# Attention in units of two heads, with a joint value projection, the output projection behind the next queries and keys, and the queries and keys evicted ahead of the output sums

**Profile.** One profiled execution on the slowest core, in us unless ns is written; L12 is line 12 of the kernel. 1 busy time (PEld: TensorE's weight loads), 2 busy tenths in 40 slices (PEclk: granted clock), 3 DMA queues, 4 the chain that ended last, 5 costly groups with the idle time before them and its releaser, 6 DMA issues. The chain is left out here.

```text
span 1760.6 us, 38292 instructions
## 1 busy us (share of the span) xinstructions
PE 1647.0 (94%) x13186; PEld 1425.7 (81%) x13186; DVE 1123.6 (64%) x2924; ACT 750.7 (43%) x1622; POOL 734.1 (42%) x673
## 2 busy tenths in 40 slices
PE   5799999999999999977679999999999999998797
PEld 1599999999999999963558888888888888887686
DVE  4465566665665566673846666666666666667787
ACT  3334443343444334343424444444444444443664
POOL 2255555555555555562531222222222222227465
PEclk8699999999999999998789999999999999999898
DMA  4200000000000000020001111111111111110001
GB/s 160 113 21 21 19 19 19 19 19 19 19 19 19 19 19 19 4 68 1 21 3 54 45 43 43 43 43 43 43 43 43 44 45 44 44 32 20 1 13 37
DMA packets 41829, 60.21 MB, mean 34 GB/s; under 512 B 6025, under 2 KB 32429, under 8 KB 41521
## 3 DMA queue, kind: packets, MB, share of 16 engines
q1 hardware_dynamic: 41776, 59.54, 11.5%
HBM read 40.64 MB, written 2.10 MB: 24 GB/s over the span
## 5 line engine op out<-in xcount | busy, mean ns | idle before, releaser
L1944 POOL TENSOR_TENSOR c_v<-c_v_raw,c_wv_and_bv 128x512 f32<-128x512 f32 x64 | 81.1, 1267 | 485.5 <-ACT c_v_raw L1773 485.4
L1791 ACT ACTIVATE c_probs<-c_masked_scores,c_minus_max_scaled,rrms 128x256 f32<-128x256 f32 x256 | 150.9, 591 | 105.1 <-DVE c_minus_max_scaled L1894 105.1
L1880 DVE TENSOR_TENSOR c_attnT_lo<-c_ps,c_attnT_hi 128x512 fp32r<-128x512 f32 x64 | 44.3, 692 | 194.4 <-ACT c_attnT_hi L1807 194.4
L103 PE MATMUL a_ps<-a_w_hi,hTh 128*128 128x256 f32 x512 | 150.0, 293 | 8.1 <-POOL a_w_lo L718 8.1
L105 PE MATMUL a_ps<-a_w_hi,hTl 128*128 128x256 f32 x512 | 143.3, 280 | 0.0
L104 PE MATMUL a_ps<-a_w_lo,hTh 128*128 128x256 f32 x512 | 143.2, 280 | 0.0
L643 DVE TENSOR_TENSOR a_k<-a_ps,a_sig_kv 128x512 f32<-128x512 f32 x64 | 44.3, 692 | 148.5 <-ACT a_sig_kv L597 148.5
L597 ACT ACTIVATE a_sig_kv<-a_ps 128x512 f32<-128x512 f32 x128 | 76.6, 599 | 131.4 <-PE a_ps L105 131.4
L1681 PE MATMUL c_ps<-c_kT_wrapped,c_qT 128*64 128x256 f32 x1024 | 125.5, 388 | 1.4 <-DVE c_kT_wrapped L1847 1.4
L1669 PE MATMUL c_ps<-c_wv_and_bv,hTf 128*128 128x128 f32 x1024 | 125.9, 277 | 0.0
L1669 PEld LDWEIGHTS c_ps<-c_wv_and_bv,hTf 128*128 128x128 f32 x1024 | 120.4, 194 | 0.0
(11 more groups left out here) (345 smaller groups left out, 5064.9 us busy)
## 6 DMA issues: line engine op xcount, KB each, us to landing
w_landing<-in_w SPq DMA_DIRECT2D x16, 512.0 KB, 3.1
c_v_from_half<-c_v SPq DMA_DIRECT2D x64, 128.0 KB, 2.2
then_keys_norm_and_first<-in_w SPq DMA_DIRECT2D x16, 384.0 KB, 2.9
c_v_from_half<-c_v SPq DMA_DIRECT2D x64, 96.0 KB, 2.2
then_keys_norm_and_first<-in_wqk SPq DMA_DIRECT2D x2, 2056.0 KB, 10.6
BR<-in_wmod SPq DMA_DIRECT2D x2, 1536.0 KB, 9.7
then_keys_norm_and_first<-in_w_ffn SPq DMA_DIRECT2D x16, 192.0 KB, 2.4
wo_landing<-in_wo SPq DMA_DIRECT2D x16, 128.5 KB, 2.1
```

What stands on the lines that cost most here:

```text
L103: pe.matmul(out, lh, rh, start=start, stop=False)
L1791: act.activation(pr[:, t, :], Sm[:, t, :], ACT.Exp, bias=nmq[:, t:t + 1], scale=rr[:, 2, b * T + t:b * T + t + 1], accum_out=den[:, b % 2, ...
L1944: pool.tensor_tensor(v[:, b % 2], v0[:], bcast(wvb[:, D:D + P], 1, T), ALU.add).then_inc(s_v, 1)
```

**Timings so far.**

| | before |
|---|---|
| time, median of 3 (lowest to highest) | 1759.68 us (1759.68 to 1768.73) |
| profiled execution: its own time, its span | 1762.36 us, 1760.6 us |
| busy share of the span: PE, DVE, ACT, POOL | 94%, 64%, 43%, 42% |
| from 900 to 1510 us (610 us): PE, DVE, ACT, POOL busy | 597.63, 406.83, 268.02, 151.51 us |
| granted TensorE clock, 900 to 1510 us; whole span | 0.99; 0.965 of full |
| DMA share of 16 engines, 900 to 1510 us | 0.16 |

**Reference program.**

```python
q = _rmsnorm(x @ wq.T + bq, gq); k = _rmsnorm(x @ wk.T + bk, gk); v = x @ wv.T + bv
k_sh, v_sh = k[:, idx], v[:, idx]                      # 16 cyclic shifts of the sequence
q_all = jnp.stack([q] + [jnp.roll(q, c, axis=-1) for c in CHANNEL_SHIFTS], axis=0)
scores = jnp.einsum('cblhd,bslhd->blhsc', q_all, k_sh) * scale
attn = jax.nn.softmax(jnp.einsum('blhsc,c->blhs', scores, w_mix[0]), axis=-1)
out = jnp.einsum('blhs,bslhd->blhd', attn, v_sh).reshape(B, L, H * D) @ wo.T + bo
```

**Modification.** Units go over two heads (r = 0, 1) within a batch, and over the four batches within a pair of heads. One value projection multiplies a 128-token tile of the hidden states, in three fp32r passes, by the value weights of both heads side by side (256 columns); half a batch is done per unit, two units ahead. TensorE projects the queries and keys of the next unit before the outputs of the last. VectorE evicts those queries and keys before the output sums. Weights of the two heads are staged one after the other, in the units 6 and 7 of a pair (on GpSimd behind the ternary products in unit 7). Some small unused tiles are put ahead of others in SBUF. The rest follows from that (semaphore counts, DMAs by pair; the bias and gain of the last residual are done tile by tile).

```diff
+    sb("y_lead", [P, 16])
...
+        sp.dma_start(g["land_odd"][:, 0:3 * D], a["w1"][1]).then_inc(s_first, 16)
+        sp.dma_start(g["land_odd"][:, 3 * D:], a["rows1"][1].partition_broadcast(P)).then_inc(s_first, 16)
...
-    wqm = sb("wq_mixed", [P, D])
-    bqm = sb("bq_mixed", [P, 1])
-    wh = sb("w_hi", [P, 2 * D], F32R)
-    wl = sb("w_lo", [P, 2 * D], F32R)
-    wvb = sb("wv_and_bv", [P, D + P])
-    bqk = sb("bq_bk", [P, 2])
+    wqm = sb("wq_mixed", [P, 2, D])
+    bqm = sb("bq_mixed", [P, 2, 1])
+    sb("w_lead", [P, 8])
+    wh = sb("w_hi", [P, 2, 2 * D], F32R)
+    wl = sb("w_lo", [P, 2, 2 * D], F32R)
+    wvh = sb("wv_hi", [P, KT, 2 * P], F32R)
+    wvl = sb("wv_lo", [P, KT, 2 * P], F32R)
+    bv = sb("bv", [P, 2 * P])
+    bqk = sb("bq_bk", [P, 2, 2])
...
-    woh = sb("wo_hi", [P, D], F32R)
-    wol = sb("wo_lo", [P, D], F32R)
+    woh = sb("wo_hi", [P, 2, D], F32R)
+    wol = sb("wo_lo", [P, 2, D], F32R)
...
-    v0 = sb("v_raw", [P, T, P])
-    v = sb("v", [P, 2, T, P])
-    vh = sb("v_from_half", [P, 2, T, P])
+    v0 = sb("v_raw", [P, 2, 2 * P])
+    v, vh = (hTf[:, k, :].rearrange("p (n t d) -> p n t d", n=2, t=T) for k in range(2))
...
+    sb("attnT_lead", [P, 48])
...
-    N = H1
+    N = H1 // 2
     x, BR = g["x"], g["BR"]
-    MIX = 2
+    order = [(b, r) for b in range(B) for r in range(2)]
...
-        def project_v(h, b, u):
-            reach(pe, s_wv, h + 1)
-            reach(pe, s_v0, u)
-            for t in range(T):
-                c = slice(b * S + t * P, b * S + (t + 1) * P)
+        def project_v(p, b, half, k):
+
+            reach(pe, s_wv, 2 * (p + 1))
+            reach(pe, s_v0, k)
+            for i in range(2):
+                c = slice(b * S + (2 * half + i) * P, b * S + (2 * half + i + 1) * P)
                 for kt in range(KT):
-                    mm = pe.matmul(ps[:, bpv, t * P:(t + 1) * P], hTf[:, kt, c], wvb[:, kt * P:(kt + 1) * P],
-                                   start=kt == 0, stop=kt == KT - 1)
+                    mm = three_pass(pe, ps[:, bpv, 2 * i * P:2 * (i + 1) * P], (hTh[:, kt, c], hTl[:, kt, c]),
+                                    (wvh[:, kt, :], wvl[:, kt, :]), kt == 0, kt == KT - 1)
             mm.then_inc(s_pv, 1)
...
-        def step(h, b):
-            u, last = 4 * h + b, is_last(h, N) and b == B - 1
-            hn, bn = (h, b + 1) if b < B - 1 else (h + 1, 0)
+        def step(p, b, r):
+            j = 2 * b + r
+            u, more = 8 * p + j, not is_last(p, N)
             scores(u)
-            if b == MIX and not is_last(h, N):
+            if j in (5, 6) and more:
                 reach(pe, s_yl, u)
-                mix(h + 1)
+                mix(p + 1, j - 5)
+            if j < 7 or more:
+                after = (p, b, 1) if r == 0 else (p, b + 1, 0) if b < B - 1 else (p + 1, 0, 0)
+                project(*after, u + 1, bpq, 0, s_pq, s_q)
+                project(*after, u + 1, bpk, 1, s_pk, s_k)
             if not (isinstance(u, int) and u == 0):
-                project_out(h if b else h - 1, u - 1)
-            if not last:
-                project(hn, bn, u + 1, bpq, 0, s_pq, s_q)
-                project(hn, bn, u + 1, bpk, 1, s_pk, s_k)
+                project_out(p if j else p - 1, 1 - r, u - 1)
             transpose_probs(u)
-            if not last:
-                project_v(hn, bn, u + 1)
-            if b == MIX and not is_last(h, N):
-                reach(pe, s_mixed, h + 2)
-            attend(b, u)
-
-        mix(0)
-        project_v(0, 0, 0)
-        project(0, 0, 0, bpq, 0, s_pq, s_q)
-        project(0, 0, 0, bpk, 1, s_pk, s_k)
-        over(nc.tensor, N, lambda h: [step(h, b) for b in range(B)])
-        project_out(N - 1, 4 * N - 1)
+            if b < B - 1 or more:
+                project_v(p if b < B - 1 else p + 1, (b + 1) % B, r, u + 2)
+            if j in (5, 6) and more:
+                reach(pe, s_mixed, 2 * p + j - 2)
+            attend(p, b, r, u)
+
+        mix(0, 0)
+        project_v(0, 0, 0, 0)
+        project(0, 0, 0, 0, bpq, 0, s_pq, s_q)
+        project(0, 0, 0, 0, bpk, 1, s_pk, s_k)
+        reach(pe, s_mixed, 1)
+        mix(0, 1)
+        project_v(0, 0, 1, 1)
+        reach(pe, s_mixed, 2)
+        over(nc.tensor, N, lambda p: [step(p, b, r) for b, r in order])
+        project_out(N - 1, 1, 8 * N - 1)
...
-        def stage_v(h):
-
-            reach(act, s_wl, 32 * h)
-            reach(act, s_pv, 4 * h)
-            reach(act, s_v, 4 * h)
-            act.copy(wvb[:], land[:, 2 * D:3 * D + P]).then_inc(s_wv, 1)
-
-        def stage(h):
-
+        def stage_v(p):
+
+            reach(act, s_wl, 64 * p)
+            reach(act, s_pv, 8 * p)
+            for r in range(2):
+                act.copy(wvh[:, :, r * P:(r + 1) * P],
+                         land[r][:, 2 * D:3 * D].rearrange("p (k n) -> p k n", k=KT)).then_inc(s_wvh, 1)
+            reach(act, s_v, 8 * p)
+            for r in range(2):
+                act.copy(bv[:, r * P:(r + 1) * P], land[r][:, 3 * D:3 * D + P]).then_inc(s_wvh, 1)
+
+        def stage(p, r):
+
+            h, done = 2 * p + r, 8 * p - 1 + r
             reach(act, s_mixed, h + 1)
-            reach(act, s_pk, 4 * h)
-            act.copy(wh[:, 0:D], wqm[:]).then_inc(s_whi, 1)
-            act.copy(wh[:, D:2 * D], land[:, D:2 * D]).then_inc(s_whi, 1)
-            reach(act, s_q, 4 * h)
-            reach(act, s_k, 4 * h)
-            act.copy(bqk[:, 0:1], bqm[:])
-            act.copy(bqk[:, 1:2], head_col(2, h)).then_inc(s_bqk, 1)
-
-        def v_raw(u):
-            reach(act, s_pv, u + 1)
-            reach(act, s_v, u)
+            reach(act, s_pk, done)
+            act.copy(wh[:, r, 0:D], wqm[:, r]).then_inc(s_whi, 1)
+            act.copy(wh[:, r, D:2 * D], land[r][:, D:2 * D]).then_inc(s_whi, 1)
+            reach(act, s_q, done)
+            reach(act, s_k, done)
+            act.copy(bqk[:, r, 0:1], bqm[:, r])
+            act.copy(bqk[:, r, 1:2], head_col(2, h)).then_inc(s_bqk, 1)
...
-            if b == B - 2 and not is_last(h, N):
-                stage_v(h + 1)
-                stage(h + 1)
+            if j == 5 and more:
+                stage_v(p + 1)
+            if j > 5 and more:
+                stage(p + 1, j - 6)
...
-            if b == MIX and not is_last(h, N):
-                mixed(h + 1)
-            if b == MIX - 1 and not is_last(h, N):
-                scale_rolls(h + 1)
+            if j in (5, 6) and more:
+                mixed(p + 1, j - 5)
+            if j in (4, 5) and more:
+                scale_rolls(p + 1, j - 4)
+            if j < 7 or more:
+                q_out(p if j < 7 else p + 1, 1 - r, u + 1)
+                k_out((b + r) % B, 1 - r, u + 1)
             if not (isinstance(u, int) and u == 0):
-                sum_out((b - 1) % B, u - 1)
-            if b == 2:
-                ternary_compare(h)
+                sum_out(b if r else (b - 1) % B, 1 - r, u - 1)
+            if j % 4 == 2:
+                ternary_compare(2 * p + j // 4)
             reach(dve, s_exp, 4 * u + 4)
             reach(dve, s_acc, 2 * u - 2)
-            dve.reciprocal(rd[:, b % 2, :], den[:, b % 2, :]).then_inc(s_rd, 1)
-            if not last:
-                q_out(h if b < B - 1 else h + 1, (b + 1) % B, u + 1)
-                k_out((b + 1) % B, u + 1)
+            dve.reciprocal(rd[:, r, :], den[:, r, :]).then_inc(s_rd, 1)
             reach(dve, s_attn, u)
             reach(dve, s_tr, 2 * u + 2)
             dve.tensor_copy(pT[:, T:2 * T, :].rearrange("p j n -> p (j n)"), ps[:, bs + 1, :]).then_inc(s_pTd, 1)
...
+        def stage_v(p):
+            for r in range(2):
+                c = slice(r * P, (r + 1) * P)
+                reach(pool, s_wvh, 4 * p + r + 1)
+                pool.tensor_tensor(wvl[:, :, c], land[r][:, 2 * D:3 * D].rearrange("p (k n) -> p k n", k=KT),
+                                   wvh[:, :, c].bitcast(F32), ALU.subtract).then_inc(s_wv, 1)
+
+        def v_out(p, b, r, k):
+            reach(pool, s_v0, k + 1)
+            reach(pool, s_wvh, 4 * (p + 1))
+            reach(pool, s_attn, k - r - 2)
+            pool.tensor_tensor(v[:, b % 2, 2 * r:2 * r + 2], v0[:], bcast(bv[:], 1, 2), ALU.add).then_inc(s_v, 1)
...
+            j = 2 * b + r
+            u, more = 8 * p + j, not is_last(p, N)
+            if b < B - 1 or more:
+                v_out(p if b < B - 1 else p + 1, (b + 1) % B, r, u + 2)
+            if j == 5 and more:
+                stage_v(p + 1)
+            if j % 4 == 3:
+                if j == 7 and more:
+                    reach(pool, s_mix, 2 * p + 4)
+                ternary_weights(2 * p + j // 4)
             if b == 0:
-                reach(pool, s_woh, h + 1)
-                pool.tensor_tensor(wol[:], oland[:], woh[:].bitcast(F32), ALU.subtract).then_inc(s_wo, 1)
-            if b == B - 2 and not is_last(h, N):
-                stage(h + 1)
-            if is_last(h, N):
-                if b == 0:
+                reach(pool, s_woh, 2 * p + r + 1)
```

(215 more changed lines are left out.)

40 lines of the change are left out of this document (16 added, 24 removed).

**After the run.** Change in run time: +1.3%.

The changed kernel takes 1786.22 us (median of 4 runs, 1783.47 to 1787.46) where the kernel before takes 1760.83 us on the same chip. The ratio, taken from the means, is 1.013, 95% interval 1.0108 to 1.0153: slower by 1.3%, clear of noise (the medians lie 1.4% apart). The forecast was 1772 us with a range of 1752 to 1786 us: the right side, but only about half the size, and the time lies just over the range.

The account below looks back on a forecast made before the run. The prediction took TensorE to set the pace, busy 597.63 of 610 us from 900 to 1510 us. About 38 us saved against about 50 us added made it 12 us slower, 1772 us, range 1752 to 1786 us.

Parts of the forecast that it names:

- The new order frees TensorE of 0.39 us behind the scores: Output projection behind the scores waits 0.39 us for attended values' low part; queries and keys would not: 49 units, 19 us saved.
- The joint value projection saves: Value projection on TensorE, 1.79 us per unit, would take 1.53 us as twelve 256-column matmuls: 0.3 us less, 64 times, 19 us.
- The comparison stops TensorE: VectorE's 1.68 us ternary comparison, ahead of the transposed probabilities' copy, would stop TensorE about 1.4 us, 16 times, 22 us added.
- The second head's weights come 3.4 us late: GpSmd's weights behind the ternary products would reach TensorE at 4.9 us, wanted at 1.5 us: 3.4 us, 7 times, 24 us.
- The first head's weights come 0.4 us late: First head's weights would reach TensorE 0.4 us late, 7 times, adding 3 us.
- The start costs 1 to 2 us: The start would cost 1 to 2 us more.

**Why the forecast had the right side and half the size.**

The change is 1.3% slower because two pieces of work on other engines stand in the wrong place of in-order programs once TensorE and VectorE run in the new order. VectorE does the ternary comparison ahead of the copy that TensorE waits for, and GpSimd makes the second head's weights behind the ternary products. With the comparison behind the copy alone the kernel took 1756.39 us, with the weights first alone 1753.63 us, with both 1727.49 us, 2.1% faster than the kernel before (1764.81 us beside these three). The changed kernel took 1786.22 us, beside 1760.83 us. With the old order put back and the two pieces left where they are it took 1748.26 us (beside 1763.45 us): the waits are there too, but shorter.

Point by point. Below, a plain unit is one batch of one head without a mix or a comparison, and the attention phase is the time from its first scores to the next phase.

- *The new order frees TensorE of 0.39 us behind the scores in 49 units, 19 us.* This is the step that failed. It read 0.39 us of idle time as a wait for VectorE's low part of the attended values. The time is the same with the output projection behind the scores, the channel mix or the queries: 1.88 us from the scores to the next weight load. With both moves the new order is no faster than the old one (1727.49 against 1724.03 us). The trace of the kernel before could have said so. The load at 1200.88 us follows that low part by 0.4 us, and the profile gives "issue", and no engine, as what ended the idle time:

```profile
1199.78 0.69 DVE L1880 TENSOR_TENSOR c_attnT_lo<-c_ps,c_attnT_hi 128x512 fp32r<-128x512 f32 x1 [3.12 <-ACT c_attnT_hi L1807]
```

With the scores computed over 128 stationary columns instead of two halves of 64 (other scores than the task's) the gap of a plain unit vanished, and 0.2 us ahead of the scores with it. The Trainium skill (TensorEngine Tiling (Array Packing), Key Properties) states it in one line: "Changing tiling mode (not just tile) drains the TensorE". The trace agrees in that both gaps went with the halves; the plain unit became 0.30 us shorter by it. That run also has eight matmuls where there were sixteen, so it shows that the gaps belong to the half-width scores, and not which property of theirs makes them.
- *The joint value projection saves 0.26 us per unit, counted as 0.3, 19 us.* Between the starts of matmuls it takes 1.50 us where it took 1.79, so this term was nearly right by itself (between weight loads the difference is 0.38 us). The price came from the output projection, whose 1.53 us included a first matmul of 0.22 us where the others take 0.12. But the plain unit became 0.46 us shorter, 29 us in all, and 0.51 us with the old order put back. Of what the other groups gave, no part was isolated.
- *The comparison stops TensorE for 1.4 us, 16 times, 22 us.* Right in mechanism and nearly in size: 1.54 us in 15 units, 4.3 us in the last, 27 us. Moving it behind the copy shortened the attention phase by 24.4 us.
- *The second head's weights come 3.4 us late, 7 times, 24 us.* They are ready at 4.83 us, as forecast, but what they hold back would not have started at 1.5 us but at 1.88, so each wait is 3.0 us. Behind three of the seven TensorE's clock was granted at half speed for some 3.4 us, 1.6 us more each. Together 26 us; making them first shortened the phase by 25.0 us.
- *The first head's weights come 0.4 us late, 3 us.* They cost 0.03 to 0.13 us each, as they come within the gap that is there anyway.
- *The start costs 1 to 2 us.* Too little: the first unit takes 14.3 us, where it took 9.3. From the last TensorE instruction of the phase ahead to the second unit's scores it is 30.2 us where it was 26.2, 4 us more.
- *Not in the sum.* The last unit with a comparison took 16.75 us in the kernel before. VectorE's small operations ran there beside GpSimd's operations for the last residual and took longer, the comparison took 4.78 us (1609.97 to 1614.75) and not 1.68, and TensorE waited 4.6 us for the copy behind it:

```profile
1610.70 2.36 POOL L1986 TENSOR_TENSOR x<-x,acc 128x1024 f32<-128x1024 f32 x1
1610.75 2.33 DVE L1870 TENSOR_SCALAR c_t_scales<-c_t_scales 128x6 bf16<-128x6 bf16 x1
```

With the residual spread over the units and the comparison behind the copy that unit takes 10.16 us, which saves 6 us beyond the gain of a plain unit; how much of that each of the two brings was not measured. The channel mixes save 2 us more: 14 units of 10.95 us, 0.66 us over a plain unit, for 15 of 11.50, 0.75 us over one.

The waits in the attention phase come to 52.9 us, and without them it is 31.1 us shorter than before: 21.8 us slower. Put in the forecast's terms, with the start counted as a cost, about 58 us stand against 37 where the forecast had 50 against 38. So the saved side was right by luck: the 19 us of the gap were not there, and 10 us more in the plain unit, 6 us in the last one and 2 us of mixes stood in for them. The side of the slowdown was forecast for the right reason, the two waits.

The profiled spans differ by 21.1 us, the medians by 25.4 us: the profiled execution was the fastest of the four. A share of this difference may be that the clock falls behind more of the waits in other executions (five of seven in one profile with the waits in place), but that was not counted in them.

**What to carry to other kernels.**

Before a group on the bounding engine is moved to take away a wait, look at what the profile names as its releaser, when that releaser was done, and whether the gap is the same behind every occurrence: here a fixed gap stayed with the scores, whatever product came behind them. When the order on one engine changes, go through the in-order programs of the others, and put what the bounding engine wants soonest ahead of work that has time; here two moves of a few lines turned 1.3% slower into 2.1% faster. A gain can hide in such a change: undo its parts one at a time. Here the plain unit had become 0.46 us shorter, 29 us in all, in a kernel that was 25 us slower. And check a total term by term: 38 us saved was forecast and 37 us came, but half of it from elsewhere.

**What was not expected of the hardware.**

- Between groups with 128 stationary columns and the scores with 64, the weight loads show 0.20 us ahead of the scores and 0.39 us behind them, in every unit. Full-width scores, eight loads in 1.60 us for sixteen in 1.49, took both gaps away in a plain unit and made it 0.30 us shorter, so the gaps seen at the loads overstate what they cost.
- VectorE's smallest operations can last as long as a GpSimd operation beside them: one on 6 elements per partition took 2.33 us instead of 0.17 and ended 0.03 us behind a GpSimd operation of 2.36 us; others took 0.65 us instead of 0.17 beside GpSimd operations of 0.72 us. No run took the GpSimd operations away, so the cause is read from the times that they end together.
- A wait of 2.9 us was enough for the granted clock to fall to 0.52 in some cases (three of seven in one execution, five of seven in another) and not in the rest, at otherwise equal units; each fall cost 1.6 us. Behind the waits of 1.5 us no unit was longer than the wait explains.
